# Two local-attention layers reordered from head pairs to blocks of 512 queries

## The diff under test

- A unit is now (block of 512 queries, pair of heads, kind); both heads of the pair go together, 512 columns each, in the two banks of one PSUM tile, and there are 72 units instead of 88 a layer. Four exp buffers instead of three.
- The context is made by four matmuls with 64 columns of weights for every piece: values of both heads into one bank, sums (ones) of both into the other. ScalarE copies the context out, VectorE turns and inverts the sums of both heads, GpSimd multiplies.
- Values are projected for all heads at once, 128 tokens by 512 columns; q and k by pair and block.
- The L2 norm is made per block and pair: GpSimd squares, one matmul with a block of ones sums and broadcasts, ScalarE takes log and exp, VectorE multiplies. The exp bias comes from the largest q and k scales, once.
- A plan gives each slot its groups. The output projection of a block, the ln1 norms of blocks 1 to 3 and the il norms of blocks 0 and 1 stand in slots beside later blocks; their casts, squares, subtractions and products are spread over slots of VectorE, ScalarE and GpSimd.
- ln1 of block 0 is begun in the last pair of the dense layer. Trig tables are loaded eight times a layer instead of 32.

The diff, cut to its core:

```diff
-PIECES = {"x": ((0, 0, 512, 0), (3, 384, 512, 512), (1, 128, 512, 640)),
-          "y": ((2, 256, 512, 0),),
-          "w1": ((-1, 0, 512, 0), (0, 0, 512, 512)),
...
-          "w3": ((-3, 0, 256, 0), (2, 256, 512, 256))}
-WIDTH = {"x": 1024, "y": 256, "w1": 1024, "w2": 1024, "w3": 512}
+PIECES = {"a": ((-1, 0, 512, 0),), "b": ((0, 0, 512, 0),), "c": ((-2, 0, 384, 0), (3, 384, 512, 384)),
...
+EDGES = {"a": 384, "b": 0, "c": 256, "d": 0, "e": 128, "f": 0, "g": 0}
 LUNITS = local_units()
-NLU = len(LUNITS)
-NLG = 4 * NLU
-LWEAVE = [LGranule(*g) for g in (
-    ("qp", 0, 0), ("qp", 0, 1), ("qp", 1, 0), ("qp", 1, 1), ("qr", 0, 1), ("qp", 2, 0), ("qp", 2, 1),
-    ("qr", 1, 1), ("qp", 3, 0), ("qp", 3, 1), ("qr", 2, 1), ("kp", 0, 0), ("kp", 0, 1), ("qr", 3, 1),
-    ("n2q", 0, 1), ("kp", 1, 0), ("kp", 1, 1), ("kp", 2, 0), ("kp", 2, 1), ("kp", 3, 0), ("kp", 3, 1),
-    ("nwq", 0, 1), ("qb", 0, 1), ("kr", 0, 1), ("n2k", 0, 1), ("qb", 1, 1), ("kr", 1, 1),
-    ("v", 0, 0), ("v", 0, 1), ("qb", 2, 1), ("kr", 2, 1), ("nwk", 0, 1), ("v", 1, 0), ("v", 1, 1),
-    ("qb", 3, 1), ("kr", 3, 1), ("bc", 0, 1), ("v", 2, 0), ("v", 2, 1), ("kb", 0, 1), ("kb", 1, 1),
-    ("v", 3, 0), ("v", 3, 1), ("kb", 2, 1), ("kb", 3, 1))]
-LGROUPS = [(g.kind, g.b) for g in LWEAVE if g.half == 1]
-LSLOT = [g * NLU // len(LWEAVE) for g in range(len(LWEAVE))]
...
+def lstart(i):
+    return 3 * i if i < 4 else 12 + 5 * (i - 4)
+def soft_norms(l):
+    il = ((("il", l), 0, 29), (("il", l), 1, 47))
+    return il if l else (("ln1", 1, -7), ("ln1", 2, 5), ("ln1", 3, 17)) + il
+def soft_before(l, tag, t):
+    order = [(a, b) for layer in (0, 1) for a, b, _ in soft_norms(layer)]
+    i = order.index((tag, t))
+    return order[i - 1] if i else ("ln1", 0)
+def local_plan(l):
+    plan = {n: [] for n in range(LFIRST, NLG + 2)}
+    for i in range(16):
+        b, p = divmod(i, 4)
+        end = lstart(i) - 2
+        if 1 <= i <= 4:
+            steps = (("q", "k"), ("qr", "qn"), ("kr", "kn"))
+        else:
+            steps = (("q",), ("k",), ("qr",), ("qn", "kr"), ("kn",))
+        for j, kinds in enumerate(steps):
+            plan[end - len(steps) + j] += [LGroup(kind, b, p) for kind in kinds]
+    fill = [(n, LGroup("v", b, i)) for b, slots in
+            enumerate(((-6, -5, -4, -3), (6, 7, 8, 9), (27, 28, 29, 30), (36, 37, 38, 47)))
+            for i, n in enumerate(slots)]
+    fill += [(20 * b - 1 + d, LGroup("o", b - 1, d)) for b in (1, 2, 3) for d in range(8)]
+    for tag, t, at in soft_norms(l):
+        fill += [(at + 4, LGroup("sm", t, tag)), (at + 5, LGroup("sq", t, tag))]
+    for n, g in fill:
+        plan[n].insert(1, g)
+    plan[NLG + 1] += [LGroup("o", 3, d) for d in range(8)]
+    return plan
+LPLAN = [local_plan(l) for l in (0, 1)]
+LORDER = [[g for n in sorted(plan) for g in plan[n]] for plan in LPLAN]
...
+def tensor_local_group(k, e, v, l, g):
+    n = LORDER[l].index(g)
+    out = k.bank(3, n % 2)
...
+    if g.kind in ("q", "k", "v") and g.i == 0:
+        e.wait_ge(*k.s.hf.at("x2" if l else "ln1", g.b, 7))
+    if g.kind in ("q", "k"):
+        if g.b == 0 and g.kind == "q":
+            e.wait_ge(*(k.s.ld_wq, k.s.ld_wk, k.s.ld_wl, k.s.ld_wl)[g.i].at(l))
...
+            mm = e.matmul(out, k.HF[:, c, tok:tok + 128], v.WV[:, c, :], start=c == 0, stop=c == 7)
+    elif g.kind in ("qr", "kr"):
+        e.wait_ge(*k.s.act_l.at(l, g.kind[0], g.b, g.i))
+        mm = e.matmul(out, v.perm, v.QB[block_side(g.b, g.i, g.kind) % 4], start=True, stop=True)
+    elif g.kind in ("qn", "kn"):
+        e.wait_ge(*k.s.sql.at(l, g.kind[0], g.b, g.i))
+        mm = e.matmul(out, v.BD, v.SQ[g.kind == "kn"], start=True, stop=True)
+    elif g.kind == "o":
+        if g.i == 0:
+            e.wait_ge(*k.s.normd.at("l", l, g.b, 3))
+            if g.b == 0:
+                e.wait_ge(*k.s.ld_wo.at(l))
         for p in range(4):
-            mm = e.matmul(k.bank(3 * (i % 4 // 2), i % 2), v.WO[:, p, 128 * d:128 * d + 128],
-                          v.Q[p][:, 512 * t:512 * t + 512], start=p == 0, stop=p == 3)
-        mm.then_inc(*k.s.wo.tick("l", l, t, d))
...
+        tag, t = g.i, g.b
+        e.wait_ge(*(k.s.lcast if g.kind == "sm" else k.s.lsq).at(tag, t, 7))
+        for d in range(8):
+            mm = e.matmul(out, v.ones, hf_block(k, t, d) if g.kind == "sm" else soft_square(k, tag, t, d),
+                          start=d == 0, stop=d == 7)
+    mm.then_inc(*k.s.grp.tick("l", l, g))
...
 def tensor_local_scores(k, e, v, l, n):
-    p, u = n // NLU, LUNITS[n % NLU]
-    head = slice(64 * u.h, 64 * u.h + 64)
-    q, kk, s = v.Q[p], v.K[p % 2], k.ps[n % 2]
-    if u.h == 0 and u.first:
-        e.wait_ge(*k.s.dve_l.at(l, p, "qb", u.qt))
-        e.wait_ge(*k.s.dve_l.at(l, p, "kb", u.qt))
+    u = LUNITS[n]
+    i = 4 * u.b + u.p
+    if u.first:
+        e.wait_ge(*k.s.dve_l.at(l, "kn", u.b, u.p))
     for jj, lo, hi, col in PIECES[u.kind]:
-        key, q0 = 128 * (4 * u.qt + jj), 512 * u.qt
...
+        kk = v.K[(i if jj >= 0 else i - 4) % 6]
+        for h in range(2):
+            head = slice(64 * h, 64 * h + 64)
+            mm = e.matmul(k.bank(n % 2, h)[:, col:col + hi - lo], kk[head, 128 * (jj % 4):128 * (jj % 4) + 128],
+                          v.Q[u.b % 2][u.p][head, lo:hi], start=True, stop=True)
     mm.then_inc(*k.s.score.tick("l", l, n))
...
+    u = LUNITS[n]
+    a = v.A[n % NLA]
+    if u.first:
+        if u.p == 0:
+            e.wait_ge(*k.s.act_l.at(l, "v", u.b, 3))
+        i = 4 * u.b + u.p
+        if i or l:
+            before = ("l", l) + divmod(i - 1, 4) if i else ("l", 0, 3, 3)
+        else:
+            before = (7, 3)
+        e.wait_ge(*k.s.ctxc.at(*before))
+        e.wait_ge(*k.s.ctxt.at(*before))
...
     e.wait_ge(*k.s.tri.at("l", l, n))
-    for i, (jj, lo, hi, col) in enumerate(PIECES[u.kind]):
-        mm = e.matmul(ctx[:, lo:hi], v.V[p % 2][:, 4 * u.qt + jj, 64 * u.h:64 * u.h + 128],
-                      a[:, col:col + hi - lo], start=u.first and i == 0,
-                      stop=u.last and i == len(PIECES[u.kind]) - 1)
+    pieces = PIECES[u.kind]
+    for i, (jj, lo, hi, col) in enumerate(pieces):
+        vv = v.V[(u.b if jj >= 0 else u.b - 1) % 3][:, jj % 4, 128 * u.p:128 * u.p + 128]
+        start, stop = u.first and i == 0, u.last and i == len(pieces) - 1
+        for bank in range(2):
+            for h in range(2):
+                mm = e.matmul(k.bank(2, bank)[64 * h:64 * h + 64, lo:hi],
+                              v.ones[:, 0:64] if bank else vv[:, 64 * h:64 * h + 64],
+                              a[:, 512 * h + col:512 * h + col + hi - lo], start=start, stop=stop)
     mm.then_inc(*k.s.ctxd.tick("l", l, n))
...
+def vector_soft_cast(k, e, tag, t, d):
+    if t > 0:
+        e.wait_ge(*k.s.hf.at(tag, t - 1, 7))
+    e.wait_ge(*(k.s.res.at("d", t, d) if tag == "ln1" else k.s.res.at("l", tag[1], t, d)))
+    e.tensor_copy(hf_block(k, t, d), ln_source(k, tag, t, d)).then_inc(*k.s.lcast.tick(tag, t, d))
+def vector_soft_apply(k, e, v, l, tag, t, d):
+    tmp = v.LT[d % 2]
+    before, t0, d0 = (tag, t, d - 2) if d >= 2 else soft_before(l, tag, t) + (d + 6,)
+    if before[0] == "il":
+        e.wait_ge(*k.s.hf.at(before, t0, d0))
+    else:
+        e.wait_ge(*ln_applied(k, before, t0, d0))
+    e.wait_ge(*k.s.lrs.at(tag, t))
+    e.tensor_tensor(tmp, ln_source(k, tag, t, d), v.NM, op=ALU.add).then_inc(*k.s.lsub.tick(tag, t, d))
+    if d % 2 == 0:
+        dst = tmp if tag[0] == "il" else ln_source(k, tag, t, d)
+        e.wait_ge(*k.s.lsub.at(tag, t, d))
+        e.tensor_tensor(dst, tmp, v.INV, op=ALU.mult).then_inc(*k.s.lapply.tick(tag, t, d))
...
+    elif g.kind in ("qn", "kn"):
+        s = block_side(g.b, g.i, g.kind)
+        if s:
+            b0, i0 = divmod((s - 1) // 2, 4)
+            e.wait_ge(*k.s.dve_l.at(l, "kn" if s % 2 == 0 else "qn", b0, i0))
+        e.activation(v.L, bank, AF.Ln, bias=v.tiny).then_inc(*k.s.ac.tick())
+        e.wait_ge(*k.s.ac.latest())
+        e.activation(v.L, v.L, AF.Exp, scale=-0.5).then_inc(*k.s.act_l.tick(l, *g))
...
+def gpsimd_local_side(k, e, v, l, g):
+    s = block_side(g.b, g.i, g.kind)
+    e.wait_ge(*k.s.act_l.at(l, *g))
     if s >= 2:
-        s0 = s - 2
-        e.wait_ge(*k.s.dve_l.at(l, s0 // 8, "qk"[s0 // 4 % 2] + "r", s0 % 4))
-    e.tensor_tensor(v.T1[s % 2], v.QB[s % 4], v.CB[s % 4][:, 0, :],
-                    op=ALU.mult).then_inc(*k.s.t1.tick(l, s))
+        b0, i0 = divmod((s - 2) // 2, 4)
+        e.wait_ge(*k.s.dve_l.at(l, g.kind + "n", b0, i0))
+    e.tensor_tensor(v.SQ[s % 2], v.QB[s % 4], v.QB[s % 4], op=ALU.mult).then_inc(*k.s.sql.tick(l, *g))
...
+def gpsimd_local_norm(k, e, v, l, n):
+    u = LUNITS[n]
+    e.wait_ge(*k.s.inv.at("l", l, u.b, u.p))
+    e.wait_ge(*k.s.ctxc.at("l", l, u.b, u.p))
+    e.tensor_tensor(v.Q[u.b % 2][u.p], v.CX, v.RT2, op=ALU.mult).then_inc(
+        *k.s.normd.tick("l", l, u.b, u.p))
```

(156 more changed lines are left out.)

594 lines of the change are left out of this document (226 added, 368 removed), and 1 row of the table PIECES.

## The computation

```python
# layer 0: dense causal attention, 16 heads of 64, scores times rel_emb[clipped distance]
x1 = softmax_causal((x@Wq)(x@Wk)^T * a_k / 8) @ (x@Wv) @ Wo + bo     # the kernel adds x and normalizes: "ln1"
# then two local layers, 8 heads of 64, window 512
for l in (0, 1):
    h = shift_token(x)                      # the upper half of the features comes from the token before
    q, k, v = split(h @ wqkv[l])
    q, k = rotary_xpos(l2norm(q) * qs, l2norm(k) * ks)
    # a query sees the 512 keys before it and itself: its own block of 512 and the block before
    o = softmax(where(mask, -max, 8 * q @ k^T)) @ v
    x = x + o @ wo[l]
    h = layernorm(shift_token(x)) * lg + lb     # "il" norms
    a, g = split(h @ w1[l] + b1)                # 2730 wide each
    x = x + (a * gelu(g)) @ w2[l] + b2
# the kernel adds the spilled x1 and normalizes once more: "fl" norms
```

## Baseline

| | us |
|---|---|
| median of 3 runs | 2431.32 (2424.33 to 2597.69) |
| profiled execution, its time and its span | 2425.66, 2424.1 |
| busy over the span: TensorE, VectorE, ScalarE, GpSimd | 2051.3, 1029.3, 1019.4, 560.4 |
| cores' spans, granted clock | 2412.7 to 2424.1, 0.928 to 0.932 |
| exp of a local unit (L1250, 176 of them, ScalarE) | 163.7 busy, 0.94 each |
| exp of a dense unit, two heads (L1201, ScalarE) | 1.12 each |
| values of both local layers (L723, 1024 matmuls, TensorE) | 87.4 busy |

### One profiled run, no edit

One profiled execution on the slowest core, in us unless ns is written; L12 is line 12 of the kernel. 1 busy time (PEld: TensorE's weight loads), 2 busy tenths in 40 slices (PEclk: granted clock), 3 DMA queues, 4 the chain that ended last, 5 costly groups with the idle time before them and its releaser, 6 DMA issues.

```text
span 2424.1 us, 32461 instructions; the slowest of 8 cores (2412.7 to 2424.1 us)
## 1 busy us (share of the span) xinstructions
PE 2051.3 (85%) x10578; PEld 872.1 (36%) x10768; DVE 1029.3 (42%) x1617; ACT 1019.4 (42%) x1387; POOL 560.4 (23%) x717
## 2 busy tenths in 40 slices
PE   5898988879657777879999999677778799999995
PEld 3233333223223333334444444333433344444442
DVE  2455555444555665634311221456666343124213
ACT  0666666566734444554211211344546542222122
POOL 3334333231223333210000000133332101000101
PEclk9999999989878987789999999999887899999997
DMA  8031010020352220124444444322210247435942
GB/s 118 10 114 19 10 19 9 36 35 14 103 149 66 66 75 15 21 35 71 81 72 73 78 76 85 113 72 60 75 23 13 36 75 139 79 64 113 167 83 82
DMA packets 51665, 160.23 MB, mean 66 GB/s; under 512 B 7216, under 2 KB 11440, under 8 KB 49968
## 3 DMA queue, kind: packets, MB, share of 16 engines
q0 software_dynamic: 30080, 98.81, 24.5%
q1 hardware_dynamic: 21424, 59.34, 7.6%
HBM read 231.76 MB, written 16.78 MB: 103 GB/s over the span
## 4 chain that ended last, share of the span: by engine, by line
PE 71%; DVE 10%; issue 8%; ACT 6%; DMA 4%; DVEq 0%; POOL 0%; ACTq 0%; POOLq 0%; SPq 0%
PE PS L811 13%; PE PS L798 12%; PE PS L797 11%; PE PS L652 5%; PE PS L594 5%; PE PS L723 4%; PE PS L715 3%; PE PS L630 3%; PE PS L696 2%; PE PS L600 2%; PE PS L768 2%; PE PS L754 2%; DMA POOL<-w1P 2%; PE PS L607 1%; ACT POOL L1250 1%
## 5 line engine op out<-in xcount | busy, mean ns | idle before, releaser
L797 PE MATMUL PS<-HF,POOL 128*128 128x512 bf16 (+1 forms) x1353 | 514.5, 380 | 33.7 <-ACT HF L1334 26.1
L798 PE MATMUL PS<-HF,POOL 128*128 128x512 bf16 (+1 forms) x1408 | 534.6, 380 | 3.6 <-DMA POOL<-w1P 0.7
L1142 DVE SCALAR_TENSOR_TENSOR POOL<-PS,SMALL,POOL 128x512 bf16<-128x512 f32 (+1 forms) x176 | 132.1, 750 | 448.9 <-ACT POOL L1377 448.7
L811 PE MATMUL PS<-POOL 128*128 128x512 bf16 (+1 forms) x1379 | 315.4, 380 | 3.7 <-DMA POOL<-w2P 1.4
L1201 ACT ACTIVATE SQT<-PS,DS 128x1024 bf16<-128x1024 f32 (+1 forms) x231 | 252.0, 1121 | 128.4 <-DVE PS L888 65.6
L1377 ACT ACTIVATE POOL<-PS,SMALL 128x512 f32<-128x512 f32 (+1 forms) x176 | 120.9, 687 | 425.8 <-PE PS L798 425.7
L797 PEld LDWEIGHTS PS<-HF,POOL 128*128 128x128 bf16 (+1 forms) x1408 | 136.9, 97 | 209.6 <-issue 44.9
L888 DVE TENSOR_TENSOR PS<-PS,RS 128x768 f32<-128x768 f32 (+1 forms) x120 | 130.2, 1085 | 175.4 <-PE PS L630 168.8
L811 PEld LDWEIGHTS PS<-POOL 128*128 128x128 bf16 (+1 forms) x1408 | 132.2, 98 | 187.7 <-issue 44.1
L1250 ACT ACTIVATE POOL<-PS,DS 128x1024 bf16<-128x1024 f32 (+2 forms) x176 | 163.7, 939 | 85.2 <-PE PS L768 84.0
L798 PEld LDWEIGHTS PS<-HF,POOL 128*128 128x128 bf16 (+1 forms) x1408 | 137.5, 98 | 165.9 <-issue 1.9
(11 more groups left out here) (151 smaller groups left out, 2648.9 us busy)
## 6 DMA issues: line engine op xcount, KB each, us to landing
POOL<-w1P POOLq DMA_DIRECT2D x88, 512.0 KB, 5.2
POOL<-CSH SPq DMA_DIRECT2D x64, 512.0 KB, 3.7
POOL<-w2P POOLq DMA_DIRECT2D x32, 704.0 KB, 6.4
XT<-xT SPq DMA_DIRECT2D x4, 2048.0 KB, 13.3
x1spill<-XT SPq DMA_DIRECT2D x4, 2048.0 KB, 8.9
XT<-x1spill POOLq DMA_DIRECT2D x16, 512.0 KB, 9.5
outT<-XT SPq DMA_DIRECT2D x8, 1024.0 KB, 5.1
POOL<-wqkvP POOLq DMA_DIRECT2D x24, 256.0 KB, 4.4
```

What stands on the lines that cost most here:

```text
L797: e.matmul(a[0:aw], w[:, c, 0, 0:aw], rhs, start=c == 0, stop=c == 7)
L798: mm = e.matmul(g[0:aw], w[:, c, 1, 0:aw], rhs, start=c == 0, stop=c == 7)
L811: mm = e.matmul(y, w[0:kw, kk, :], k.MC[0:kw, kk, 512 * half:512 * half + 512], start=kk == 0, stop=kk == NK - 1)
L1142: e.scalar_tensor_tensor(k.MC[0:aw, kk, 512 * half:512 * half + 512], ffn_bank(k, th, i, 0)[0:aw], lnp(k, l, "b1a")[0:aw, kk:kk + 1], gelu ...
```

## Measured

Faster: a run takes 6.7% less time than it did.

The changed kernel takes 0.9332 of the time before (95% interval 0.9296 to 0.9369): 2265 and 2268 us against 2424 to 2431 us, 162 us less by the ratio. The median of all four executions is 2309.52 us, because in two of them one die ran at a lower granted clock; the comparison leaves those out. 2195 us had been predicted, so the direction was right and the gain, 236 us, was put half again too high.

A forecast was written before the change was run, and what follows sets the result against it. TensorE was taken to bound the local layers at 85% busy; savings of 144 us in the first and 92 in the second, FFNs unchanged, gave 2431 - 236 = 2195 us, range 2135 to 2265.

The forecast's parts named there:

- 85% busy: Local layers: TensorE's assumed busy share after the change, making the first layer's stretch 312 us against 456, saving 144.
- the 58 us: Each local layer: TensorE work removed from scores, contexts, values and norm broadcasts, leaving some 265 of 323 us.
- 275 us for the second layer: Second local layer: about 367 us in all was to go to 275, saving 92.
- Its own rows: Profile rows the prediction cited: TensorE busy 77% in the second local layer's middle, at a granted clock of 0.86.
- the key side's last step: Local layers: log, exp and multiply, about 2 us, one slot ahead of its scores; may stall 16 times a layer.
- the rest comes from overlap: Local layers: three ln1 norms, two il norms and three quarters of the output projection now stand beside attention.
- The rival, five microseconds a slot: Local layers: each of 81 slots waits a full ScalarE, GpSimd, TensorE round, 405 us a layer, about 2440 us; slower 0.03.

The follow-up runs named there:

- three waits loosened: Changed kernel with the PSUM bank given back after the log, every pair's preparation a slot earlier, the sums' transpose before the norm rows: 0.9201, 2233.2 us.

## Looking back

### Why the prediction was right in direction and too high in size

The forecast was 236 us less, out of TensorE work taken away in the local layers and the rest run at 85% busy. Measured were 162 us (0.9332 of the time before).

The main cause of the gain is the attention loop of the local layers, which became lighter and was reordered: 97 of the 155 us on core 7. The parts:

- 51 and 46 us, the two attention loops themselves. The changed kernel with its output projections and inner norms put back behind attention ran the loops in 304 and 271 us, where the kernel before took 355 and 317. (In that run the first two blocks are projected from the contexts of the last two; the amount of work is the same.) In the second layer 32 of the 46 us are TensorE's busy time (238 to 206 us) and 14 its idle time. How much the order alone gave was not separated.
- 7 and 10 us, output projections and inner norms beside attention. There they lengthen the loops by 34 and 32 us and shorten what follows by 41 and 42 us, from 56 and 57 to 15. Put back behind attention they cost the kernel 42 us, 18 and 21 a layer on core 7, but some 12 us a layer of that is the tail of that run, longer than the tail of the kernel before (68 and 69 us against 56 and 57).
- 26 us, the dense layer, where VectorE now empties the projection banks at the head of its slot. This edit alone, made on the kernel before, gave 0.9893 of its time, 26 us.
- 15 us between the dense layer's last context and the first local projection (45 to 29 us), where norms of the dense output used to stand as a block.

Point by point:

- The prediction took scores and contexts to fall from 106 to about 85 us, values from 44 to 30, and 23 us of norm matmuls to go, 58 us in all. By these groups' own times it was 106.2 to 79.7, 42.6 to 31.1 and 42.7 to 12.8, 68 us in the second layer. Part of this is luck. Before and after, the values are the same number of columns; they got cheaper because 23 of their 43 us had lain at the lower clock level and only 2 of 31 do now. With time at the lower level counted half (an estimate), values cost 31 and 30 us and contexts 43 and 43; only the scores (43 to 27) and the norm matmuls (100 fewer) became lighter.
- It then took the 58 us off TensorE's busy time of the first layer, 323 us, and kept 265. That was too low: the layer has 286 us (27.8 up to the first local projection and 257.8 from there), and the second layer's went from 277 to 242 only. Two reasons are in the trace. Times of single groups were taken off a union, although groups overlap: in the second layer all lines together fell by 54 us and the union by 34. And the lower clock level fell on other work: the same q, k and output matmuls went from 95.8 to 114.3 us, with 32 us of the q and k projections at the lower level where it had been 6, while the granted clock of the layer stayed at 0.86. Why the lower level meets the projections now was not tested.
- The prediction took TensorE to be 85% busy, so that 265/0.85 = 312 us, and 275 us for the second layer, which it does not work out and which stands for 234 us of work. This is the step that failed. Its own rows had the loop at 77%, and no row shows why it should rise. TensorE is 77% busy in the second layer's loop, 75% before: taking work out did not take waits out. Its idle time in the two layers was 97 and 76 us where the forecast had 47 and 41. That is 85 of the 114 us by which the two local layers were put too short (383 against 312, 318 against 275); the rest is the busy time of the point above. The dense layer did run at 86% (508 of 589 us). A local slot also carries a chain of projection, copy, rotation, square, norm, log, exponential and multiply; that this chain is the difference was only argued.
- It said that the key side's last step, about 2 us, may stall the scores 16 times a layer. The right wait was named and its price put inside the 85%. It was the dearest of the three tried: with the preparation of every pair moved one slot earlier, nothing else, the kernel took 2235 us, 31 less, at a granted clock of 0.86 and 0.90 in the local layers instead of 0.84 and 0.86, and the scores' wait for that multiply, 11.8 us in the second layer, was gone. Some other waits shrank with it.
- It said that the rest comes from overlap. That came, but small: the moved groups cost 32 to 34 us in the slots, about their own TensorE time, and saved 41 and 42 us behind attention.
- It left the FFNs as they were: right, within 2 us. The dense layer was silently taken to stay as well and gave 26 us; without that the miss would have been 100 us, not 74. This too was luck.
- That ScalarE and GpSimd would stay below TensorE was right: 176 and 172 of 303 us busy in the second loop. The rival, five microseconds a slot, did not come: a slot takes 3.8 us (303 us for 80 slots). Its 2440 us are not worked out either: 405 us in place of 456 and of 367 would give 2418.

Is the loop bound by TensorE or by waits? Both in part. The value matmuls computed a second time, with no new hand-over, took 36 and 31 us in the two layers the first time and lengthened the kernel by 33 us, half of that. Groups that come with hand-overs (outputs, norm rows) cost nearly their full time. Giving a PSUM bank back one instruction earlier, after the log, changed nothing (0.9328 against 0.9332): that wait shrank and those beside it grew.

Part of the waiting that was taken away came back as clock. In the first FFN the granted clock is 1.00, in the local layers 0.84 to 0.86, which is 2.4 GHz with 28 to 32% of the time at 1.2 GHz; the kernel with the earlier preparation and the one with twice the value work both raise it. The Trainium skill, page "TensorE: Matmul & The Clock Gate", section "A second HAM failure mode: psum-queue depth-cycling", says that short idle times between matmul groups that cycle through PSUM banks can make the clock swing between its levels. The trace agrees in kind: with three waits loosened the second layer's granted clock rose from 0.86 to 0.89, and of the 18 us gained there 9 were TensorE's busy time for the same matmuls.

### What to carry to other kernels

Work removed from the busiest engine of a loop that also waits does not bring its share divided by a hoped-for utilisation: keep the measured utilisation of that loop unless the change removes waits by name. Take removed work from the union of the busy time, not from sums of groups that overlap, and look at which clock level a group ran before calling it dear. In a slotted software pipeline look for the one producer chain that ends in the same slot as its consumer begins, and move it a slot ahead; here that was two numbers for 31 us. And look whether the work that frees a PSUM bank for TensorE stands behind other work in the other engine's slot: four lines moved gave 26 us in the dense layer, though a bank given back one instruction earlier gave nothing in the local ones.

### What was not expected of the hardware

- More work raised TensorE's granted clock: adding 128 matmuls to the second layer took it from 0.86 to 0.89 while the idle time fell only from 76 to 71 us, and TensorE's busy time grew by 20 us for 31 us of matmuls.
- The lower clock level falls on different work in the two kernels, for the same granted clock of the layer: on 55% of the values' time and 9% of the q and k projections' before, on 6% and 43% after.
- Half-width context matmuls (64 columns of weights each, two PSUM banks), twice as many, cost no more than the full-width ones they replace: 448 take 48.8 us where 224 took 53.8 for the same keys and queries, and the difference is the clock level (about 43 us each with time at the lower level counted half, an estimate).
- GpSimd went from 124 to 174 us of busy time in the second layer (its mask over both heads takes 0.98 us in the mean) and is named only once in TensorE's larger waits, with 4.0 us for the last product ahead of the output projection.
